# Attention's probabilities times values in four strips of 32 columns, with the division by the sums in rows of queries

## The edit

A head's weights become 32 columns wide: two heads of a couple share one layout of 16 value columns, and one column of ones stands behind them, at column 16 or 17. Four heads are one group, and head r of a group writes the partitions 32r to 32r+31, so two groups add up in one PSUM area. A group is computed once per two pairs, from four buffers of probabilities. The contexts and sums are copied out by one instruction, transposed to rows of queries, divided there, and transposed back for the output projection, whose rows are reordered on the host. The steps of `POST` move, up to two slots later.

```diff
-T_LAG, PV_LAG = 3, 4
+T_LAG, PV_LAG = 3, 5
...
-        prob = nwork[:, :].rearrange("p (n i c) -> p n i c", n=2, i=2)
+        prob = rawf[:, 5120:8192].rearrange("p (n i c) -> p n i c", n=4, i=2)
...
+        def value_slots(v, a):
+
+            return v.rearrange("p j (c a r) x -> p j c a r x", c=2, a=2)[:, :, :, a]
...
-            def context(s, par, k):
...
-                pe.wait_ge(masked, 8 * s + k + 1)
-                for i in range(2):
-                    h = 2 * k + i
-                    c = T * (h // 8)
-                    mm(psC[:, 0, c:c + T], vm[par][:, 0, h, :], prob[:, k % 2, i, P:3 * P],
-                       start=h % 8 == 0, stop=False, skip_group_check=True)
-                    last = mm(psC[:, 0, c + P:c + T], vm[par][:, 1, h, :], prob[:, k % 2, i, 0:P],
-                              start=False, stop=h % 8 == 7, skip_group_check=True)
+            def context(s, par, gr):
+                c, a = divmod(gr, 2)
...
+                pe.wait_ge(masked, 8 * s + 2 * gr + 2)
+                for half in range(2):
+                    for r in range(GROUP):
+                        out_ap = psC[SLOT * r:SLOT * (r + 1), 0, T * c + P * half:T * (c + 1)]
+                        pr = prob[:, (2 * gr + r // 2) % 4, r % 2, :]
+                        last = mm(out_ap, vm[par][:, half, GROUP * gr + r, :], pr[:, P:3 * P] if half == 0 else pr[:, 0:P],
+                                  start=half == 0 and a == 0, stop=half == 1 and a == 1, skip_group_check=True)
                 last.then_inc(pv_ps, 1)
...
-                if step == "wo":
+                if step == "ctxq":
+                    pe.wait_ge(ctx_copied, m + 1)
+                    need(pe, out_ready, m)
+                    for j in range(2):
+                        for c in range(2):
+                            last = tr(psC[:, 1, (2 * j + c) * P:(2 * j + c + 1) * P],
+                                      ctx_sb[:, c * T + j * P:c * T + (j + 1) * P], ident[:, :])
+                    last.then_inc(ctxq_ps, 1)
+                elif step == "ctxT":
+                    pe.wait_ge(ctx_normed, m + 1)
+                    for j in range(2):
+                        last = tr(psC[:, 1, j * P:(j + 1) * P], ctx_n[:, j, :], ident[:, :])
+                    last.then_inc(ctxT_ps, 1)
+                elif step == "wo":
...
-            POST = [(13, "wo"), (16, "fT"), (17, "ffn1a"), (18, "ffn1b"), (20, "ffn2")]
+            POST = [(12, "ctxq"), (13, "ctxT"), (15, "wo"), (18, "fT"), (19, "ffn1a"), (20, "ffn1b"), (22, "ffn2")]
...
-                    a_(ctx_sb[rows_, 0:T], psC[0:64, 0, cols], ACT.Copy)
-                    a_(ctx_sb[rows_, T:2 * T], psC[64:128, 0, cols], ACT.Copy).then_inc(ctx_copied, 1)
+                if step == "ctx":
+                    act.wait_ge(pv_ps, 4 * (m + 1))
+                    need(act, ctxq_ps, m)
+                    a_(ctx_sb[:, :], psC[:, 0, :], ACT.Copy).then_inc(ctx_copied, 1)
...
-            POST = [(0, "ctx_a"), (11, "ctx_b"), (17, "fT"), (17, "gelu_a"), (18, "gelu_b")]
+            POST = [(11, "ctx"), (14, "ctxT"), (18, "fT"), (19, "gelu_a"), (20, "gelu_b")]
...
-                    chain.link(v_.reciprocal(rden[:, :], ctx_sb[:, T:2 * T]))
-                    v_.tensor_tensor(ctxT[:, :], ctx_sb[:, 0:T], rden[:, :], ALU.mult).then_inc(ctx_ready, 1)
+                    dve.wait_ge(ctxq_ps, m + 1)
+                    slots = psC[:, 1, :].rearrange("p (g x) -> p g x", x=SLOT)
+                    chain.link(v_.reciprocal(rden[:, :, :], slots[:, :, 2 * DH:2 * DH + 2]))
+                    v_.tensor_tensor(ctx_n[:, :, :].rearrange("p j (g a d) -> p (j g) a d", a=2, d=DH),
+                                     slots[:, :, 0:2 * DH].rearrange("p g (a d) -> p g a d", a=2),
+                                     rden[:, :, :].unsqueeze(3).to_broadcast([P, HEADS, 2, DH]), ALU.mult)\
+                        .then_inc(ctx_normed, 1)
...
-            POST = [(11, "ctx"), (13, "x4"), (14, "norm"), (21, "out")]
+            POST = [(12, "ctx"), (15, "x4"), (16, "norm"), (23, "out")]
```

## The program it belongs to

```python
h = layernorm(x, gamma1, beta1)
Q, K, V = (h @ W + b).reshape(B, T, 16, 8).transpose(0, 2, 1, 3)     # for q, k and v
scores = einsum('bhqd,bhkd->bhqk', Q, K) / sqrt(8)
attn = softmax(where(causal, scores, -inf), axis=-1)
ctx = einsum('bhqk,bhkd->bhqd', attn, V).transpose(0, 2, 1, 3).reshape(B, T, C)
x1 = x + ctx @ Wo + bo
x2 = x1 + gelu(layernorm(x1, gamma2, beta2) @ W1 + b1) @ W2 + b2
out = x + g * (x2 - x)
```

## The kernel as it stood

| | |
|---|---|
| time before, median of 3 | 627.12 us |
| profiled execution, span | 634.6 us |
| TensorE busy, whole span | 554.7 us (87%) |
| VectorE, ScalarE, GpSimd busy | 400.1, 349.7, 199.7 us |
| TensorE share of the chain that ended last | 60% |
| TensorE busy from 413 to 443 us | 29.17 of 30 us, granted clock 0.83 |
| TensorE busy from 503 to 533 us | 28.06 of 30 us, granted clock 1.00 |
| VectorE's reciprocal of the sums, 128x256 | 1.74 us, once per sequence |
| TensorE's wait for the divided context | 4.0 us in 5 times, between 400 and 590 us |

### Profiler output for the unedited kernel

One profiled execution on the slowest core, in us unless ns is written; L12 is line 12 of the kernel. 1 busy time (PEld: TensorE's weight loads), 2 busy tenths in 40 slices (PEclk: granted clock), 3 DMA queues, 4 the chain that ended last, 5 costly groups with the idle time before them and its releaser, 6 DMA issues.

```text
span 634.6 us, 9134 instructions
## 1 busy us (share of the span) xinstructions
PE 554.7 (87%) x2741; PEld 409.6 (65%) x2741; DVE 400.1 (63%) x884; ACT 349.7 (55%) x564; POOL 199.7 (31%) x297
## 2 busy tenths in 40 slices
PE   3249999999999898879999899999899899898955
PEld 3227777767766575656777767667667677676743
DVE  5799898889888767655355375365464563755421
ACT  4357788778787676622535436435536555354422
POOL 3654323414521732244122132131230321312220
PEclk9988999999999899977779879769979999899886
DMA  8401000000000001000000100100100001000000
GB/s 284 142 1 58 34 2 1 2 1 1 0 0 0 1 1 46 2 1 1 1 0 1 55 1 1 56 1 3 51 0 17 36 0 54 2 7 2 2 9 8
DMA packets 8706, 13.99 MB, mean 22 GB/s; under 512 B 929, under 2 KB 6103, under 8 KB 8671
## 3 DMA queue, kind: packets, MB, share of 16 engines
q1 hardware_dynamic: 8671, 13.57, 6.5%
HBM read 12.51 MB, written 1.05 MB: 21 GB/s over the span
## 4 chain that ended last, share of the span: by engine, by line
PE 60%; DVE 22%; issue 6%; ACT 6%; POOL 2%; DMA 2%; SPq 1%; DVEq 0%; ACTq 0%; POOLq 0%
PE psC L818 9%; PE psA L773 5%; PE psC L820 4%; PE psA L641 3%; PE psA L772 3%; PE psD L692 3%; PE psB L641 3%; PE psC L759 3%; PE psC L752 3%; PE psA L642 3%; PE psA L643 3%; PE psD L699 3%; DVE hidh L1216 2%; DVE hidl L1217 2%; PE psB L642 2%
## 5 line engine op out<-in xcount | busy, mean ns | idle before, releaser
L1333 DVE TENSOR_REDUCE rmax<-psA 128x2 f32<-128x512 f32 x64 | 44.0, 687 | 105.4 <-PE psA L775 105.2
L1217 DVE TENSOR_TENSOR hidl<-work,hidh 128x512 fp32r<-128x512 f32 x128 | 91.4, 722 | 29.9 <-ACT hidh L1018 26.0
L1014 ACT ACTIVATE work<-psA,pcol 128x512 f32<-128x512 f32 x128 | 88.0, 688 | 39.2 <-PE psA L643 35.1
L990 ACT ACTIVATE nwork<-psB 128x768 f32<-128x768 f32 x64 | 51.9, 811 | 78.0 <-PE psB L804 77.6
L566 POOL TENSOR_SCALAR_AFFINE_SELECT nwork<-nwork 128x512 f32<-128x512 f32 x64 | 40.9, 642 | 157.5 <-ACT nwork L990 157.4
L450 POOL TENSOR_TENSOR ysum<-ysum,work 128x512 f32<-128x512 f32 x24 | 36.0, 1501 | 99.4 <-DVE work L1226 99.4
L1018 ACT ACTIVATE hidh<-work 128x512 fp32r<-128x512 f32 x96 | 60.7, 632 | 3.1
L641 PE MATMUL psA<-hh,wh 128*128 128x512 f32 (+1 forms) x128 | 57.7, 451 | 4.2 <-DVE hl L1101 3.4
L641 PE MATMUL psB<-hidh,wh 128*128 128x512 f32 x128 | 52.0, 406 | 4.5 <-DVE hidl L1217 4.3
L773 PE MATMUL psA<-wh 24*128 24x256 f32 x128 | 53.4, 417 | 0.0
L642 PE MATMUL psA<-hl,wh 128*128 128x512 f32 (+1 forms) x128 | 51.9, 405 | 0.0
(11 more groups left out here) (220 smaller groups left out, 1196.0 us busy)
## 6 DMA issues: line engine op xcount, KB each, us to landing
raw<-in_moe_w SPq DMA_DIRECT2D x8, 512.0 KB, 7.8
raw<-in_mlp_w SPq DMA_DIRECT2D x8, 512.0 KB, 3.4
mrow<-in_mlp_rows SPq DMA_DIRECT2D x8, 192.0 KB, 3.3
X<-in_x SPq DMA_DIRECT2D x4, 256.0 KB, 10.0
out<-X SPq DMA_DIRECT2D x8, 128.0 KB, 1.9
wffn<-in_att_w SPq DMA_DIRECT2D x1, 512.0 KB, 6.9
cond_sb<-in_cond_w SPq DMA_DIRECT2D x1, 324.0 KB, 3.3
arow<-in_att_rows SPq DMA_DIRECT2D x1, 320.0 KB, 7.6
```

Of the source, the lines that this page charges most:

```text
L990: a_(prob[:, k % 2], psB[:, :, P:4 * P], ACT.Exp, scale=scale).then_inc(prob_ready, 1)
L1014: a_(hid[:, n % 4, :], psA[:, n % 2, :], ACT.Relu, bias=col("b1", n)).then_inc(hid_ready, 1)
L1217: v_.tensor_tensor(hidl[:, n % 4, :], hid[:, n % 4, :], hidh[:, n % 4, :].bitcast(F32), ALU.subtract)\
L1333: chain.step(v_.tensor_reduce(rmax[:, 1, 2 * k:2 * k + 2], psA[:, :, 0:T], AX_X, ALU.max))
```

## Expected

The prediction took TensorE to bound the attention stage and summed 627 - 48 (strips) + 6 (transposes) + 8 (load waits) + 12 (clock and other chains) = 605 us, with a range of 580 to 630.

## Timing with the edit

The edit cost 2.6% of the run time.

The changed kernel takes 642.14 us, the median of 4 runs (638.82 to 646.53), against 624.5 us for the kernel before, over 4 runs in all. The ratio is 1.0256 with an interval of 1.0198 to 1.0314: slower by 2.6%, clear of noise, though the interval begins just under 2%; 605 us and a faster kernel were forecast.

The account below looks back on a forecast made before the run.

Parts of the forecast that it names:

- Column strips of float32 run side by side: Attention's products of probabilities and values: four 32-column strips overlap, 32 groups at about 0.65 us, 21 us, counted as 35 us.
- The forecast's other way out: Same products: float32 column strips run one after another, only the additions remain, about 640 us; chance of slower 0.12.
- That removes 48 us from the time: Products of probabilities and values in attention: some 83 us before, 35 us counted after, so 48 us removed.
- A lower clock and other exposed chains cost 12 us: Between two score rounds, with less work there: VectorE's maxima, copies and a lower clock after waits show, 12 us, a guess.
- VectorE's maxima: Between two score rounds in attention: they will show with less work there, as part of the guessed 12 us.
- The load of the expert weights is waited for: After the later feed-forward end and store: 7.0 us to cover, about 5.3 us of work, five sequences wait, 8 us.
- Six transposes per sequence cost 6 us: Added TensorE transposes in attention: six a sequence at about 0.13 us, 6 us over eight sequences.

## Review

### Why the forecast was wrong

**Main cause.** TensorE's granted clock fell in the attention stage from a mean of 0.88 to 0.71 and took back what the strips saved. In full-clock time (length times mean clock) the stage needed 252 us after the change and 303 us before, yet TensorE was busy in it for 308.9 us and 309.6 us. New waits then raised its idle time from 35.0 to 45.9 us, so that the stage lasted 354.8 us instead of 344.6 us. That lighter work for TensorE is enough to bring the clock down is shown by an experiment that has none of the change's other parts: when three quarters of the products of probabilities and values were simply left out of the old kernel, its clock fell to 0.69 in the stage, and it took 638.7 us against 627.7 us, 1.6% longer (interval 0.4 to 2.8%), with some 62 us less work for TensorE at full clock. With the strips widened to 128 columns again and the rest of the change kept, the stage's clock rose from 0.71 to 0.84.

The reasoning, step by step:

- *Column strips of float32 run side by side.* Right. Four heads took 0.79 us at full clock instead of 2.6 us; 32 groups would be 25 us, where 35 us were counted. The Trainium skill, "TensorE: Matmul & The Clock Gate", section "Measured speedup vs the span model", gives 2.38 times for three strips of columns; the trace's 3.3 times for four (2.6 / 0.79) agrees in kind. The forecast's other way out, strips that run one after another at about 640 us, gave nearly the right time by luck: its cause did not occur.
- *That removes 48 us from the time.* Wrong, and the step that failed: it subtracted TensorE's time as if the clock stayed what it was in the old kernel. At full clock the strips removed even more, some 65 us, as the changed kernel with products of 128 columns again shows, but only 26 us of these were seen in the time (668.2 us without them, 642.1 us with them; by the ratios to the old kernel, 1.0583 and 1.0256, some 20 us). The clock is not a constant of the stage; it changed with the work that was taken out.
- *A lower clock and other exposed chains cost 12 us.* This term was a guess, far too small, and it looked for a lower clock only behind waits. VectorE's maxima, which it named, cost nothing: TensorE waited for them 2.5 us in the whole span, against 2.6 us before. Between runs of one and the same kernel 0.01 of mean clock over the span went with 4.4 us (the kernel before) to 5.5 us (the changed one). The change lowered that clock from 0.937 to 0.824 (medians), which by these rates costs 50 to 62 us, an estimate beyond the range in which the rates were seen. With it in place of the 12 us the forecast's sum would be 643 to 655 us.
- *The load of the expert weights is waited for 1.7 us in five sequences, 8 us in all.* Right: 9.2 us in 5 waits. With the load issued ahead of the store the kernel took 631.9 us, 10 us less than the changed kernel.
- *Six transposes per sequence cost 6 us.* Too low by half, since it was counted at full clock: in the profile of the changed kernel all of them ran at half clock, 1.47 us a sequence and some 12 us in all. With the strips gone, all that the rest of the change adds, waits included, is some 14 us of full-clock time (317 against 303 us).
- *Not seen at all:* between the two halves of the feed-forward's first product the new slots left no scores and no products, so TensorE waited for the GELU, 8.6 us in 8 waits (0.9 us before). With this and the load's wait both removed the kernel took 623.1 us, a ratio of 0.9943 to the old kernel. That is all the gain that was left with these waits gone, the stage's clock being still at 0.76. About half of the 19 us came through that clock, up from 0.71, and not from the waits themselves: in the stage 10.8 us of idle and 12.6 us of busy time went.

The two new waits are not what keeps the clock low in the main. With both removed TensorE was idle in the stage for 35.2 us, as before the change (35.0 us), but the clock rose only from 0.71 to 0.76, and the body of the last sequence had a clock of 0.55 as before the removal, where the old kernel had 0.94. The Trainium skill, the same page, section "HAM oscillation — how this bites in real kernels", tells of a clock that falls at waits for DMA. The trace of the changed kernel has five such falls, one at each wait for the expert load (1.43 to 2.27 us); behind that of 2.17 us, which ended at 491.43 us, eight matmuls took 3.78 us where they had taken 2.00 us in the old kernel. But most of the half clock lies elsewhere: six times there is a stretch of 13.6 to 17.0 us at half clock that follows no such wait, the clock having been at full again before it (in front of the one from 458.9 us stand waits of 0.64, 0.35 and 0.19 us for other engines). And the old kernel with three quarters of the products left out waited for loads 2.7 us in all and had the lowest clock of the stage among all the kernels, 0.69.

What stays open is which property of the lighter work counts: that fewer multiplications fill the array, or that TensorE comes sooner to the short waits for other engines. Repeating every mask matmul of the scores, some 13 us of extra dense work, left the clock at 0.72 and cost 13.6 us by the medians, 7 us by the ratios. The two were not separated further.

### What to carry to other kernels

Before TensorE time is subtracted from a stage that runs near the upper clock, ask what the clock will be without that work; the cheapest test is to leave the work out of the old kernel and time it, and here that one run would have shown how little was to be gained. Multiply a stage's length by its granted clock before and after: when the product falls and TensorE's busy time doesn't, the clock took the gain; where its idle time grew, that part belongs to the waits. When steps move by slots, look at what stands between each producer and its consumer in the new place, and at what queues behind the step that moved last: without two such waits the changed kernel was 19 us shorter, about half of it through a higher clock.

### What was not expected of the hardware

- Less work for TensorE did not make the kernel faster but a little slower: 638.7 us against 627.7 us (ratio 1.0161, 1.0038 to 1.0284) with three quarters of one product left out, at a stage clock of 0.69 instead of 0.88.
- How busy the engine looks did not tell its clock. Two stretches of the changed kernel, with the columns of the stages above:

```profile
458.90:472.50 13.60, 13.41 (x54) 7.99 (x54) 7.51 (x22) 4.08 (x7) 4.41 (x8) 0.50 0.00 0
...
472.50:489.50 17.00, 14.92 (x121) 10.34 (x120) 7.88 (x25) 10.28 (x18) 2.77 (x5) 1.00 0.09 25
```

  In the first, with scores, strips and transposes, TensorE was busy for 13.41 of 13.60 us at half clock; the clock rose at its end, after the wide projection of 128x384 columns (2.83 us). In the second it was busy for 14.92 of 17.00 us at full clock.
- Four float32 strips of 32 columns with weights of their own worked together, at full clock, at 3.3 times the speed of one after the other (0.79 us against 2.6 us).
